# A new row order for the stacked q and k operands of a split-precision attention kernel

## The chip, the cores and the metric

The kernel runs on one core of a Trainium2 chip. The metric is the device time of one execution in microseconds (us). Engines are named as the profile names them: PE (TensorE, with its weight loads as PEld), DVE (VectorE), ACT (ScalarE), POOL (GpSimd) and SP (SyncE, which here only issues DMAs). SBUF has 128 partitions; a tile's first axis is the partition.

## The reference

One transformer block on an input of 4 batches x 512 tokens x 128 channels, in float32:

```
x = x + attention(layernorm(x))      # 16 heads of 8 channels, causal, with an ALiBi slope per head
x = x + moe_like_ffn(layernorm(x))   # 8 experts of 128 -> 256 -> 128 with exact GELU, all summed, one gate per token
scores = q k^T / sqrt(8) + slope_h * key_position ; masked above the diagonal ; softmax ; times v ; projection
gate   = from the top softmax value of RMS-normed logits of 8 experts
```

## The kernel before, in words

Every float32 product that needs full accuracy is split: an operand is written as a high part (rounded to the matmul's type fp32r) plus a low part, and three products are added (high x high, high x low, low x high). For the scores the three terms are not three matmuls. They are stacked along the contraction axis, which is the partition axis: one matmul contracts over 128 partitions that hold the q and k rows of all three terms, of four heads at once (a *quad* q = 0 to 3 chooses which head's rows of k are not zero), and besides them the ALiBi term and minus the row maximum.

- `q_stack` (two copies, by batch parity) is 128 partitions x 4 sets x 512 tokens; `k_stack` is 128 partitions x 4 sets x 4 quads x 512 tokens. In the tile of quad q only the k rows of that quad hold data; the other data rows must be zero.
- Before the change, the row of depth d (0 to 7), quad q and term g (0 to 2) is partition `16*d + 4*q + g`, and every fourth partition (`... + 3`) is a constant row: ALiBi high and low part for d = 4 and 5, and the two parts of minus the maximum for d = 6 and 7.
- The stacks are first filled by ACT over all 128 partitions: `q_constants` (4 instructions for each copy) and `k_constants` (4 instructions for each half of the sets). This writes the constants and the zeros together. Then DMAs lay the data rows over it: `load_q` on SP (three DMAs of 256 KB: term 0 and 1 from `q_hi`, term 2 from `q_lo`), `load_k` on SP (8 DMAs of 32 KB for each half, from `k_hi`), `load_k_low` on POOL (4 DMAs of 32 KB for each half, from `k_lo`), and `load_max` on SP (two DMAs of 8 KB for each set, from `m_hi` and `m_lo`).

Work of the start, in program order of each engine (line numbers are those of the profile):

- DVE: statistics of batch 0 (L958, L961), the inverse square root by Newton's steps (L330, L331, then three times L334, L335, L336), the normalised x (`xn`, L967, four instructions), then the split of its transpose, `q_full` (L1011), `k_full` (L1019), v, and the first set's 12 maxima (L1047).
- POOL: `zeros` (L488), the two masks (L490, L492), a wait for the attention weights, their split (L431, L433), the memset of `v_ones` (L496) and its ones (L449), `q_lo` and `k_lo` (L444), and the DMAs of `k_lo` (L324).
- ACT: a wait for the constants, `q_constants(0)` (L598), `k_constants(0)` (L603), `q_hi` and `k_hi` (L594), `k_constants(1)`, `q_constants(1)`.
- PE: transpose (L684), projections (L673 to L675), maxima (L720), then the scores for the exponential (L742, mask L748).
- SP: input DMAs, `load_q(0)`, 16 DMAs of `load_k` for batch 0 (L324), w_proj, w2 (L404), x_res, x_in, then `load_max(0, 0)` (L387).

After that a hand-written plan of 16 places for each of the 16 (batch, set) pairs interleaves on PE the scores for the exponentials, the maxima of a later set, P x V (L767), the next batch's projections and the previous batch's FFN (L673 to L675, L835). The q and k stacks of the next batch are loaded during set 2 of a batch, and the first maxima of that batch run at the start of set 3.

Of the kernel before, what the change touches and what calls it, by code (L numbers as in the profile page):

```python
# [49 lines left out]

ROW_D, ROW_Q, CONST_TERM = 16, 4, 3
ALIBI_D, MAX_D = 4, 6
MAX_ROWS = MAX_D * ROW_D + CONST_TERM

# [44 lines left out]
def block_kernel(nc, x, w_attn, w_proj, w1, w2, columns, rows, consts, out):  # L99
# [20 lines left out]
    with ExitStack() as ctx:  # L120
# [120 lines left out]
        mask_ready = sem("mask_ready")  # L241
        q_const = sem("q_const")
        k_const = sem("k_const")
        v_filled = sem("v_filled")
# [76 lines left out]
        def send_k(queue, part, half, g, q, loaded):  # L321

            rows = QR * q + half * QR // 2
            queue.dma_start(k_stack[ROW_Q * q + g::ROW_D, 2 * half:2 * half + 2, q, :].bitcast(F32),  # L324
                            part[rows:rows + QR // 2, :].bitcast(F32)).then_inc(loaded, 16)
# [21 lines left out]
        def _(sp):  # L347
# [10 lines left out]
            def load_q(b):  # L358

                if b >= 2:  # L360
                    sp.wait_ge(e_filled, UNITS * SETS * (b - 1))
                    sp.dma_start(q_stack[b % 2][MAX_ROWS:MAX_ROWS + 2 * ROW_D - CONST_TERM:ROW_Q, :, :].bitcast(F32),
                                 zeros[0:2 * QUADS * SETS, :]).then_inc(q_loaded, 16)
                if b < 2:
                    sp.wait_ge(q_const, SETS * (b + 1))
                for g, part in ((0, 0), (1, 0), (2, 1)):
                    sp.wait_ge(q_split, 2 * b + part + 1)
                    sp.dma_start(q_stack[b % 2][g::ROW_Q, :, :].bitcast(F32),
                                 (q_hi, q_lo)[part][:].bitcast(F32)).then_inc(q_loaded, 16)

            def load_k(b, half):


                if b == 0:
                    sp.wait_ge(k_const, QUADS * (half + 1))
                else:

                    sp.wait_ge(e_filled, UNITS * (SETS * (b - 1) + 2 * half + 2))
                sp.wait_ge(k_split, 2 * b + 1)
                for q in range(QUADS):  # L380
                    for g in (0, 2):
                        send_k(sp, k_hi, half, g, q, k_loaded[half][q])

            def load_max(b, s):
                sp.wait_ge(m_ready, SETS * b + s + 1)
                for r, part in ((MAX_ROWS, m_hi), (MAX_ROWS + ROW_D, m_lo)):
                    sp.dma_start(q_stack[b % 2][r:r + ROW_D - CONST_TERM:ROW_Q, s, :].bitcast(F32),  # L387
                                 part[:].bitcast(F32)).then_inc(m_loaded, 16)
# [39 lines left out]
        def _(pool):  # L428
# [22 lines left out]
            def load_k_low(b, half):  # L451

                if b == 0:
                    pool.wait_ge(k_const, QUADS * (half + 1))
                else:

                    pool.wait_ge(e_filled, UNITS * (SETS * (b - 1) + 2 * half + 2))
# [22 lines left out]
            def norm_logits(b):  # L480
# [11 lines left out]
            pool.affine_select(out=score_mask[:], in_=zeros[:, 0:P], compare_op=ALU.is_ge, fill=MASKED_SCORE, base=0,  # L492
                               pattern=[[1, P]], channel_multiplier=-1).then_inc(mask_ready, 1)
            pool.wait_ge(wa_loaded, 16)
            split(w_attn_sb[:], w_attn_hi[:], w_attn_lo[:], wa_split, 0)
            settle(pool.memset(v_ones[0][:], 0.0))  # L496
            for e in range(2):
                set_ones(v_ones[0], e)
            split_low(0, 1)
            split_low(0, 0)  # L500
# [37 lines left out]
        def _(act):  # L538
# [57 lines left out]
            def q_constants(i):  # L596
                for s in range(SETS):
                    act.activation(q_stack[i][:, s, :], zeros[:], ACT.Identity,  # L598
                                   bias=cst[:, C_QUERY + s:C_QUERY + s + 1]).then_inc(q_const, 1)

            def k_constants(half):
                for q in range(QUADS):
                    act.activation(k_stack[:, 2 * half:2 * half + 2, q, :],  # L603
                                   cst[:, C_KEY:C_KEY + T].unsqueeze(1).to_broadcast([P, 2, T]),
                                   ACT.Copy, scale=cst[:, C_QUAD + q:C_QUAD + q + 1]).then_inc(k_const, 1)

# [610 lines left out]
def constants(H, T):  # L1217
# [7 lines left out]
    slopes = (2.0 ** (-(8.0 / H) * np.arange(1, H + 1))).astype(np.float32)  # L1225
    high = (slopes.view(np.uint32) & np.uint32(0xFFFFF000)).view(np.float32)
    for q in range(QUADS):
        heads = slice(QUADS * q, QUADS * q + SETS)
        alibi = [ROW_D * d + ROW_Q * q + CONST_TERM for d in range(ALIBI_D, MAX_D)]
        maxima = [ROW_D * d + ROW_Q * q + CONST_TERM for d in range(MAX_D, 8)]  # L1230
        c[alibi, C_KEY:C_KEY + T] = np.arange(T)
        c[maxima, C_KEY:C_KEY + T] = 1.0
        c[alibi[0], C_QUERY:C_QUERY + SETS] = high[heads]
        c[alibi[1], C_QUERY:C_QUERY + SETS] = (slopes - high)[heads]
        c[alibi + maxima, C_QUAD + q] = 1.0
    return c


def qk_order(a):
# [4 lines left out]
    q, k, v = np.split(a.reshape(-1, 3 * P), 3, 1)  # L1244
    q = q.reshape(-1, QUADS, 4, 8).transpose(0, 3, 1, 2)
    k = k.reshape(-1, QUADS, 2, 2, 8).swapaxes(-1, -2)
# [33 lines left out]
```

## Time and profile before

| | |
|---|---|
| time of the runs shown | 324.70, 325.04, 325.35 us (median 325.04) |
| the profiled execution | 324.70 us, of which the trace spans 322.9 us |
| PE busy | 290.8 us (90% of the span) |
| DVE, ACT busy | 191.2 us (59%), 193.5 us (60%) |
| POOL busy | 77.1 us (24%) |
| mean granted TensorE clock | 0.966 of full speed |

The trace is one profiled execution. Busy time is the time in which an engine runs instructions; register, branch, semaphore and DMA-issuing instructions are not counted. Spans on POOL are rough. The chain of waits is followed back from the last instruction to what released each one; where an instruction waits for several semaphores, the profile names the one that came last by its own records.

### The profile page before, as it was taken

The page shows a single profiled execution, that of the slowest core. Times are in us where ns is not written, and L with a number is a line of the kernel's source. Part 1 is how long each engine was busy: PE and PEld are TensorE (multiplying, and loading weights), DVE is VectorE, ACT ScalarE, POOL GpSimd, SP SyncE. Part 2 cuts the span into 40 slices and gives each one's busy share as a digit, 9 for nine tenths or more (in the row PEclk, how much of TensorE's full clock was granted, in tenths as well). Part 3 has the DMA queues.
Part 4 walks back from the last instruction along what each step waited for, and adds up shares of the span by engine and source line. Part 5 has one row for each costly group of instructions (what it writes and reads, how often), then busy time and mean ns, then how long its engine had stood idle before and what let it go on. Part 6 is the DMA issues. An engine that isn't in the chain of part 4 may idle for free.

```text
span 322.9 us, 5507 instructions
## 1 busy us (share of the span) xinstructions
PE 290.8 (90%) x1784; PEld 190.5 (59%) x1784; DVE 191.2 (59%) x787; ACT 193.5 (60%) x322; POOL 77.1 (24%) x211
## 2 busy tenths in 40 slices
PE   0448599999969999999999999999999999999993
PEld 0345366666646676667666676657567655655651
DVE  5528479778777758554777785647776711451011
ACT  0980245466357568758567397767587786525362
POOL 6079212420233055002321172020300500000120
PEclk9985599999999999999999999999999999999999
DMA  7243400130210013003100140011001000000101
GB/s 188 92 142 88 172 4 0 26 129 2 74 47 0 0 37 125 3 0 88 31 3 2 35 130 31 2 32 51 3 3 37 0 4 0 0 2 2 31 0 32
DMA packets 12380, 13.29 MB, mean 41 GB/s; under 512 B 2048, under 2 KB 9088, under 8 KB 12096
## 3 DMA queue, kind: packets, MB, share of 16 engines
q1 hardware_dynamic: 11328, 11.90, 12.1%
q0 software_dynamic: 1024, 1.05, 1.5%
q8 instruction: 14, 0.23, 0.3%
q14 instruction: 14, 0.11, 0.1%
HBM read 5.21 MB, written 1.05 MB: 19 GB/s over the span
## 4 chain that ended last, share of the span: by engine, by line
PE 81%; DVE 11%; ACT 3%; DMA 2%; issue 2%; SPq 0%; DVEq 0%; ACTq 0%
PE ffn_bank L835 17%; PE a_ring L742 12%; PE v_ring L720 11%; PE pv_bank L767 11%; PE a_ring L673 5%; PE a_ring L748 5%; PE a_ring L675 4%; PE a_ring L674 4%; DVE unused L1047 4%; DMA q_stack<-m_lo 1%; PE v_ring L673 1%; PE v_ring L796 1%; ACT k_stack L603 1%; PE v_ring L675 1%; PE v_ring L674 1%
## 5 line engine op out<-in xcount | busy, mean ns | idle before, releaser
L1047 DVE CUSTOM_DVE_ANT_0 unused<-v_ring,cst 128x512 bf16<-128x512 f32 (+3 forms) x256 | 112.1, 487 | 52.2 <-PE v_ring L720 47.6
L553 ACT ACTIVATE probs<-a_ring 128x512 f32<-128x512 f32 (+1 forms) x192 | 92.3, 526 | 69.3 <-PE a_ring L748 68.2
L720 PE MATMUL v_ring<-k_stack,q_stack 128*128 128x512 f32 (+3 forms) x256 | 88.5, 417 | 6.3 <-ACT k_stack L603 4.1
L742 PE MATMUL a_ring<-q_stack,k_stack 128*128 128x512 f32 (+3 forms) x256 | 76.3, 357 | 3.1 <-DMA q_stack<-m_lo 3.1
L835 PE MATMUL ffn_bank<-hidden,w_sb 128*128 128x512 f32 x128 | 66.3, 602 | 1.1 <-ACT ffn_T L579 0.8
L720 PEld LDWEIGHTS v_ring<-k_stack,q_stack 128*128 128x128 f32 x256 | 48.6, 206 | 26.5 <-issue 15.8
L570 ACT ACTIVATE hidden<-a_ring,cols_sb 128x512 f32<-128x512 f32 x64 | 43.4, 688 | 32.5 <-PE a_ring L675 32.0
L742 PEld LDWEIGHTS a_ring<-q_stack,k_stack 128*128 128x128 f32 x256 | 46.2, 195 | 10.5 <-issue 6.7
L748 PE MATMUL a_ring<-score_mask,ident_bf 128*128 128x128 bf16 (+1 forms) x192 | 47.8, 250 | 0.0
L767 PE MATMUL pv_bank<-probs,v_ones 128*32 128x256 f32 (+3 forms) x512 | 42.3, 440 | 0.0
L673 PE MATMUL a_ring<-zT_hi,w_hi 128*128 128x512 f32 x64 | 33.0, 515 | 0.8 <-DVEq L953 0.8
L748 PEld LDWEIGHTS a_ring<-score_mask,ident_bf 128*128 128x128 bf16 x192 | 18.6, 97 | 20.4 <-issue 13.1
L324 POOL DMA_DIRECT2D k_stack<-k_lo x32 | 18.1, 568 | 52.2 <-PE a_ring L748 51.5
L675 PE MATMUL a_ring<-zT_hi,w_lo 128*128 128x512 f32 x64 | 25.2, 394 | 0.0
L674 PE MATMUL a_ring<-zT_lo,w_hi 128*128 128x512 f32 x64 | 25.1, 393 | 0.0
L835 PEld LDWEIGHTS ffn_bank<-hidden,w_sb 128*128 128x128 f32 x128 | 21.5, 192 | 5.9 <-ACT hidden L570 3.1
L1047 DVE DVE_READ_ACCUMULATOR2_ANT row_max<- 128x1 f32 x256 | 21.3, 83 | 0.0
L673 PEld LDWEIGHTS a_ring<-zT_hi,w_hi 128*128 128x128 f32 x64 | 12.1, 188 | 11.3 <-issue 7.1
L767 PEld LDWEIGHTS pv_bank<-probs,v_ones 128*32 128x32 f32 x512 | 12.3, 109 | 9.8 <-issue 6.5
L330 POOL TENSOR_SCALAR var<-mean_square 128x4 f32<-128x4 f32 x4 | 0.8, 188 | 69.4 <-DVE mean_square L1113 69.2
L570 ACT ACT_TABLE_LOAD x13 | 16.7, 1283 | 0.2
L674 PEld LDWEIGHTS a_ring<-zT_lo,w_hi 128*128 128x128 f32 x64 | 12.1, 189 | 4.9 <-issue 3.6
(107 smaller groups left out, 289.6 us busy)
## 6 DMA issues: line engine op xcount, KB each, us to landing
q_stack<-q_hi SPq DMA_DIRECT2D x8, 256.0 KB
k_stack<-k_hi SPq DMA_DIRECT2D x64, 32.0 KB
x_in<-x SPq DMA_DIRECT2D x4, 256.0 KB, 3.9
hidden<-w SPq DMA_DIRECT2D x1, 1024.0 KB, 8.4
q_stack<-q_lo SPq DMA_DIRECT2D x4, 256.0 KB
k_stack<-k_lo POOLq DMA_DIRECT2D x32, 32.0 KB, 2.0
w_sb<-w SPq DMA_DIRECT2D x1, 1024.0 KB, 5.2
x_res<-x SPq DMA_DIRECT2D x4, 256.0 KB, 3.6
```

Of the source, the lines that this page charges most:

```text
L324: queue.dma_start(k_stack[ROW_Q * q + g::ROW_D, 2 * half:2 * half + 2, q, :].bitcast(F32), part[rows:rows + QR // 2, :].bitcast(F32)).then ...
L553: act.activation(probs[:, n % 2, q, KIND_AT[kind]:KIND_AT[kind] + cols], a_bank()[:, 0:cols], ACT.Exp).then_inc(e_freed, 1)
L570: act.activation(hidden[:, n % HB, :], a_bank()[:], ACT.Gelu, bias=b1_cols[:, m:m + 1]).then_inc(g_freed, 1)
L673: pe.matmul(dst, lhs[0], rhs[0], start=True, stop=False)
L674: pe.matmul(dst, lhs[0], rhs[1], start=False, stop=False)
L675: return pe.matmul(dst, lhs[1], rhs[0], start=False, stop=True)
L720: last = pe.matmul(dst[:, at:at + P * (n + 1)], q_stack[b % 2][:, s, n * P:(n + 1) * P], k_stack[:, s, q, 0:P * (n + 1)], start=True, stop ...
L742: pe.matmul(dst[:, at:at + P * (TB - j)], k_stack[:, s, q, j * P:(j + 1) * P], q_stack[b % 2][:, s, j * P:T], start=(at == 0), stop=False, ...
L748: pe.matmul(diagonal, ident_bf[:], score_mask[:].unsqueeze(1).to_broadcast([P, blocks, P]), start=False, stop=True, skip_group_check=True) ...
L767: last = pe.matmul(pv_bank[QR * q:QR * (q + 1), j * P:T], v_ones[b % 2][:, j, s, q, :], probs[:, n % 2, q, at:at + cols], start=(s % 2 == ...
L835: pe.matmul(ffn_bank[:], w2_sb[:, m, :], hidden[:, n % HB, :], start=(m == 0), stop=(m == NT - 1)).then_inc(ffn2_done, 1)
L1047: ins = dve.tensor_tensor_reduce(unused[:, (uses[0] - 1) % V_BANKS, at:at + cols], bank_[:, at:at + cols], cst[:, C_MASK + T - cols:C_MASK ...
```

## The change

The rows of the stacks get another order. A data row is now partition `32*g + 8*q + d`: each term g has 32 partitions in a row, and all constants are in the partitions 96 to 127 (ALiBi high in 96 to 99, low in 100 to 103, minus the maximum in 104 to 107 and 108 to 111, one for each quad; 112 to 127 stay zero). From this follow the other edits:

- `q_constants` and `k_constants` on ACT write partitions 96 to 127 alone, with the same number of instructions and of columns.
- The zeros of `k_stack` in partitions 0 to 95 come from two new POOL memsets of 4096 columns each, counted by a new semaphore `k_zeros`. The first stands after the two masks, ahead of the wait for the attention weights; the second after the ones of `v_ones[0]`, ahead of `q_lo` and `k_lo`. The loads of k for batch 0 wait for `k_zeros` in place of `k_const`.
- `load_q` no longer waits for `q_const` in batches 0 and 1.
- The destinations of the DMAs change from strided to adjacent partitions: for q 32 adjacent partitions instead of every fourth, for k 8 adjacent instead of every sixteenth, for the maxima 4 adjacent instead of every fourth, for the zeros of the maxima rows 8 adjacent instead of every fourth. Number and size of the DMAs are as before.
- The column order of q in the weights (made on the host) follows.

```diff
-ROW_D, ROW_Q, CONST_TERM = 16, 4, 3
-ALIBI_D, MAX_D = 4, 6
-MAX_ROWS = MAX_D * ROW_D + CONST_TERM
+CONST_ROWS = 96
+ALIBI_ROWS, MAX_ROWS = 96, 104
...
         def send_k(queue, part, half, g, q, loaded):
-            queue.dma_start(k_stack[ROW_Q * q + g::ROW_D, 2 * half:2 * half + 2, q, :].bitcast(F32),
+            queue.dma_start(k_stack[QR * g + q * D:QR * g + (q + 1) * D, 2 * half:2 * half + 2, q, :].bitcast(F32),
                             part[rows:rows + QR // 2, :].bitcast(F32)).then_inc(loaded, 16)
...
             def load_q(b):
                 if b >= 2:
                     sp.wait_ge(e_filled, UNITS * SETS * (b - 1))
-                    sp.dma_start(q_stack[b % 2][MAX_ROWS:MAX_ROWS + 2 * ROW_D - CONST_TERM:ROW_Q, :, :].bitcast(F32),
+                    sp.dma_start(q_stack[b % 2][MAX_ROWS:MAX_ROWS + 2 * QUADS, :, :].bitcast(F32),
                                  zeros[0:2 * QUADS * SETS, :]).then_inc(q_loaded, 16)
-                if b < 2:
-                    sp.wait_ge(q_const, SETS * (b + 1))
                 for g, part in ((0, 0), (1, 0), (2, 1)):
                     sp.wait_ge(q_split, 2 * b + part + 1)
-                    sp.dma_start(q_stack[b % 2][g::ROW_Q, :, :].bitcast(F32),
+                    sp.dma_start(q_stack[b % 2][QR * g:QR * (g + 1), :, :].bitcast(F32),
                                  (q_hi, q_lo)[part][:].bitcast(F32)).then_inc(q_loaded, 16)
             def load_k(b, half):
                 if b == 0:
-                    sp.wait_ge(k_const, QUADS * (half + 1))
+                    sp.wait_ge(k_zeros, half + 1)
...
             def load_max(b, s):
-                for r, part in ((MAX_ROWS, m_hi), (MAX_ROWS + ROW_D, m_lo)):
-                    sp.dma_start(q_stack[b % 2][r:r + ROW_D - CONST_TERM:ROW_Q, s, :].bitcast(F32),
+                for r, part in ((MAX_ROWS, m_hi), (MAX_ROWS + QUADS, m_lo)):
+                    sp.dma_start(q_stack[b % 2][r:r + QUADS, s, :].bitcast(F32),
...
             def load_k_low(b, half):
                 if b == 0:
-                    pool.wait_ge(k_const, QUADS * (half + 1))
+                    pool.wait_ge(k_zeros, half + 1)
...
             pool.affine_select(out=score_mask[:], in_=zeros[:, 0:P], compare_op=ALU.is_ge, fill=MASKED_SCORE, base=0,
                                pattern=[[1, P]], channel_multiplier=-1).then_inc(mask_ready, 1)
+            pool.memset(k_stack[0:CONST_ROWS, 0:2, :, :].bitcast(F32), 0.0).then_inc(k_zeros, 1)
             pool.wait_ge(wa_loaded, 16)
             split(w_attn_sb[:], w_attn_hi[:], w_attn_lo[:], wa_split, 0)
             settle(pool.memset(v_ones[0][:], 0.0))
             for e in range(2):
                 set_ones(v_ones[0], e)
+            pool.memset(k_stack[0:CONST_ROWS, 2:4, :, :].bitcast(F32), 0.0).then_inc(k_zeros, 1)
             split_low(0, 1)
             split_low(0, 0)
...
-                    act.activation(q_stack[i][:, s, :], zeros[:], ACT.Identity,
-                                   bias=cst[:, C_QUERY + s:C_QUERY + s + 1]).then_inc(q_const, 1)
+                    act.activation(q_stack[i][CONST_ROWS:P, s, :], zeros[CONST_ROWS:P, :], ACT.Identity,
+                                   bias=cst[CONST_ROWS:P, C_QUERY + s:C_QUERY + s + 1]).then_inc(q_const, 1)
...
-                    act.activation(k_stack[:, 2 * half:2 * half + 2, q, :],
-                                   cst[:, C_KEY:C_KEY + T].unsqueeze(1).to_broadcast([P, 2, T]),
-                                   ACT.Copy, scale=cst[:, C_QUAD + q:C_QUAD + q + 1]).then_inc(k_const, 1)
+                    act.activation(k_stack[CONST_ROWS:P, 2 * half:2 * half + 2, q, :],
+                                   cst[CONST_ROWS:P, C_KEY:C_KEY + T].unsqueeze(1).to_broadcast([QR, 2, T]),
+                                   ACT.Copy, scale=cst[CONST_ROWS:P, C_QUAD + q:C_QUAD + q + 1]).then_inc(k_const, 1)
...
-    q = q.reshape(-1, QUADS, 4, 8).transpose(0, 3, 1, 2)
+    q = q.reshape(-1, QUADS, 4, 8).swapaxes(-1, -2)
```

## Rows read from the trace of the kernel before

**Rows 1.** The page, busy time and share of the span.
```profile
PE 290.8 (90%) x1784; PEld 190.5 (59%) x1784; DVE 191.2 (59%) x787; ACT 193.5 (60%) x322; POOL 77.1 (24%) x211
```

**Rows 2.** Busy time in stretches: length, PE, PEld, DVE, ACT, POOL, granted clock, DMA.
```profile
22.60:37.00 14.40, 9.74 (x24) 6.47 (x25) 10.34 (x48) 2.37 (x4) 11.47 (x12) 0.50 0.53 159
...
60.00:275.00 215.00, 211.74 (x1445) 139.78 (x1444) 141.26 (x587) 145.18 (x249) 48.45 (x151) 1.00 0.12 34
```

**Rows 3.** The chain of waits, 0 to 60 us: start, us, what.
```profile
9.88 1.12 DVE xn L967 x4
...
18.37 4.16 ACT k_stack L603 x4
...
32.44 4.43 DMA q_stack<-m_lo
...
37.00 0.77 PE a_ring L742
```

**Rows 4.** Timeline of POOL, 0 to 26 us: start, us, instruction.
```profile
0.73 0.53 POOL L488 MEMSET zeros<- 128x512 f32 x1 [0.29 <-POOLq L1273]
...
1.75 0.29 POOL L492 TENSOR_SCALAR_AFFINE_SELECT score_mask<-zeros 128x128 bf16<-128x128 f32 x1
4.16 0.50 POOL L431 CAST w_attn_hi<-w_attn_sb 128x384 fp32r<-128x384 f32 x1 [2.12 <-DMA w_attn_sb<-w_attn]
4.75 0.99 POOL L433 TENSOR_TENSOR w_attn_lo<-w_attn_sb,w_attn_hi 128x384 fp32r<-128x384 f32 x1
5.68 1.81 POOL L496 MEMSET v_ones<- 128x2048 f32 x1
7.55 0.58 POOL L449 MEMSET v_ones<- 128x256 f32 x2
...
17.16 1.28 POOL L444 TENSOR_TENSOR q_lo<-q_full,q_hi 128x512 fp32r<-128x512 f32 x1 [9.03 <-ACT q_hi L594]
...
20.35 4.68 POOL L324 DMA_DIRECT2D k_stack<-k_lo  x8 [0.64 <-POOL k_lo L444]
```

**Rows 5.** Timeline of DVE, 4.99 to 7.89 us.
```profile
4.99 2.53 DVE L330 TENSOR_SCALAR rt<-mv 128x4 f32<-128x4 f32 x1
7.55 0.34 DVE L331 TENSOR_SCALAR rstd<-rt 128x4 int32<-128x4 int32 x1
```

**Rows 6.** DVE lines: duration ns min/median/max, first and last start us.
```profile
L330 DVE TENSOR_SCALAR rt<-mv x2: 171/1350/2528, 5.0 to 282.5; 128x4 f32<-128x4 f32 x2
...
L331 DVE TENSOR_SCALAR rstd<-rt x2: 169/252/336, 7.5 to 282.7; 128x4 int32<-128x4 int32 x2
...
L334 DVE SCALAR_TENSOR_TENSOR rt<-rstd x6: 161/162/164, 7.9 to 284.1; 128x4 f32<-128x4 f32 x6
...
L967 DVE TENSOR_SCALAR xn<-x_in,mv,rstd x16: 340/343/346, 9.9 to 173.8; 128x128 f32<-128x128 f32 x16
...
L1136 DVE SCALAR_TENSOR_TENSOR result<-v_ring,gate,x x16: 340/342/353, 181.6 to 319.8; 128x128 f32<-128x128 f32 x16
```

**Rows 7.** Timeline of ACT, 11 to 17 us.
```profile
11.25 4.25 ACT L603 ACTIVATE k_stack<-cst 128x1024 fp32r<-128x1024 f32 x4
16.46 0.63 ACT L594 ACTIVATE q_hi<-q_full 128x512 fp32r<-128x512 f32 x1 [0.96 <-DVEq L1013]
```

**Rows 8.** Timeline of SP, then a DMA issue of the page (last: us to landing).
```profile
19.21 10.33 SPq L324 DMA_DIRECT2D k_stack<-k_hi  x16
...
30.07 0.43 SPq L404 DMA_DIRECT2D w_sb<-w  x1
...
k_stack<-k_lo POOLq DMA_DIRECT2D x32, 32.0 KB, 2.0
```

**Rows 9.** Batch 2: two stretches (columns of rows 2), then PE's first maxima.
```profile
125.00:126.00 1.00, 1.00 (x14) 0.55 (x12) 0.76 (x6) 1.00 (x3) 0.92 (x3) 1.00 1.00 373
126.00:127.00 1.00, 1.00 (x13) 0.46 (x6) 0.92 (x3) 0.30 (x2) 0.72 (x1) 1.00 0.04 12
...
128.78 0.74 PE L720 MATMUL v_ring<-k_stack,q_stack 128*128 128x512 f32 x3
```

More of the change, by code:

```diff
@@ L242, in block_kernel @@
         q_const = sem("q_const")
+        k_zeros = sem("k_zeros")
         k_const = sem("k_const")
@@ L1226, in constants @@
     high = (slopes.view(np.uint32) & np.uint32(0xFFFFF000)).view(np.float32)
+    c[ALIBI_ROWS:MAX_ROWS, C_KEY:C_KEY + T] = np.arange(T)
+    c[MAX_ROWS:MAX_ROWS + 2 * QUADS, C_KEY:C_KEY + T] = 1.0
     for q in range(QUADS):
         heads = slice(QUADS * q, QUADS * q + SETS)
[L1229 to L1235, printed above, removed]
+        c[ALIBI_ROWS + q, C_QUERY:C_QUERY + SETS] = high[heads]
+        c[ALIBI_ROWS + QUADS + q, C_QUERY:C_QUERY + SETS] = (slopes - high)[heads]
+        c[CONST_ROWS + q:P:QUADS, C_QUAD + q] = 1.0
     return c
```

## The prediction

> **What bounds the kernel now.** I read the page first, then busy time by stretches, the chain of waits, and the timelines of the first 40 us. PE is busy 90% of the span [rows 1], and from 60 to 275 us it is busy 211.74 of 215.00 us at full clock [rows 2]: no other engine can shorten or lengthen that part unless it makes PE wait. The start is different. Between 22.6 and 37 us PE is busy 9.74 of 14.40 us at half clock [rows 2], and the chain there runs over other engines: `xn` on DVE until 11.00, the projections, ACT's split of q and k, the loads of the stacks, the maxima, and the DMA of `m_lo` that lands ahead of the first exponential's matmul at 37.00 [rows 3]. So a delay or gain on this opening chain moves the whole rest, one for one, and one in the steady part counts only beyond the slack that a load has there.
>
> **The chain of the opening, closer.** `q_hi` starts on ACT at 16.46, after 0.96 us of idling for DVE's `q_full`; ACT's constants were done at 15.50 [rows 7]. From it follow the issue of q, then 16 k DMAs on SP from 19.21 over 10.33 us, then w2 at 30.07 [rows 8], with x_res and x_in behind it, and `m_lo`, which needs 4.43 us [rows 3] where a 32 KB DMA of k needs 2.0 [rows 8]. It stands behind that bulk in the queues; against 2.0 us this is 2.4 us of slack for the maxima, and none for SP's sequence. SP's sequence begins with `q_hi`. Hence a shift of `xn` reaches 37.00 undiminished, while a gain is capped at 0.96 us by ACT.
>
> **ACT's edits: nothing.** The constants are written with the same instructions and columns, to 32 partitions instead of 128. No row shows such an activation on fewer partitions; DVE and ACT rows scale with columns, so I take 0 for it. If it were shorter it would buy nothing, since ACT already idles 0.96 us before `q_hi`. The chain names ACT's `k_constants(1)` (18.37 to 22.53) [rows 3] as what released the first maxima, but by the code PE waits only for the first four `k_const` there, which ended at 15.50 [rows 7]. What comes at that time is the DMA of `k_lo`: issued at 20.35 [rows 4], 2.0 us to landing [rows 8]. The removed wait on `q_const` was met at about 11.3, when `q_constants(0)` ended, and the wait on `k_const` at 15.50, both before `q_hi`. Removing them gains 0.
>
> **POOL's new memsets.** A memset of 512 columns took 0.53 us and one of 2048 columns 1.81 [rows 4], which is 0.83 ns a column; 4096 columns make 1.81 + 2048 x 0.83 ns = 3.51 us. The first starts when the score mask ends, at 2.0, and ends at 5.5. The split of the weights, which began at 4.16, then begins at 5.5, 1.3 us late; the `v_ones` memset ends at 8.8 instead of 7.49, the ones at 9.4 instead of 8.13. The second new memset runs from 9.4 to 12.9. For POOL itself all this is hidden: it idled 9.03 us before `q_lo` at 17.16 [rows 4], and the two take 7.0; the split weights, ready at 7.1 instead of 5.7, are wanted only behind `xn`, which ends at 11.00 [rows 3]. If that cover were gone `q_lo` would be late, and with it `k_lo` and the first maxima.
>
> **What the memsets do to DVE.** This is the step on which the sum rests. L330 is an operation on 4 columns. At 282.5 us, with POOL idle, it takes 171 ns; at 4.99 it takes 2528 ns [rows 6], and ends at 7.52, 0.03 us after POOL's `v_ones` memset (5.68 to 7.49) [rows 4, 5]. L331, begun at 7.55 together with the memsets of the ones, takes 336 instead of 169 ns [rows 5, 6], about to the end of the first of the two. The other form, L334, shows 161 to 164 ns in all six cases, one of them at 7.92 beside the second of those memsets [rows 6]. So a TENSOR_SCALAR with SBUF on both sides stands still while POOL runs a long operation, even a memset that reads nothing. `xn` is four TENSOR_SCALARs of this kind, and no row shows it beside POOL: today it starts at 9.88, after POOL has gone idle at 8.13 [rows 3, 4].
>
> The Trainium skill, page "SBUF — State Buffer", section "Who interferes with whom", has DVE share one pair of SBUF ports with GpSimd as an exclusive lock that `tensor_scalar` may take in its two-port mode; L330's 2528 against 171 ns [rows 6] agrees, and by that rule `xn` is held as well.
>
> With the change: L330 asks at 4.99 and is let in when the first new memset ends, 5.5, or after the CAST behind it, 6.0. L331 and nine Newton steps follow. Today it is 9.88 - 7.52 = 2.36 us from L330's end to `xn`; so `xn` asks at 8.0 to 8.4. Whether L334 to L336 are held by POOL's TENSOR_TENSOR (0.99 us) no row shows; that bounds them between 0 and 1.0, and I take 0.6. It does not matter for the end: `xn` asks between 8.0 and 9.4, while POOL has the `v_ones` memset, the ones and then the second new memset back to back until 12.9. As L331 got in between the two memsets of the ones, one to three of the four parts may get in earlier; the last cannot. I take two held parts: the first ends at about 12.95, the other 0.26 later (the pitch (1.12 - 0.34)/3), with some 0.1 for POOL's own delay by the parts that got in: 13.3, against 11.00 today [rows 3]. **The term is +2.3 us**, bounds +2.1 (one part held) to +3.0 (below). Behind `xn` waits all of PE's start, then `q_full`, ACT's `q_hi`, and SP.
>
> **The DMA destinations.** Same count, same bytes, same issue. How fast 32 or 8 adjacent partitions are written no row shows: lower bound 0; upper bound, the q load doubled. In batch 2 the q traffic flows at 373 GB/s until about 126.0, and the first maxima are at 128.78 [rows 9]: 2.7 us of slack for a load that takes about 2.1 us (768 KB at 373 GB/s), so even twice the time fits. At the start, 2.1 us more on q delays the first maxima by 2.1 at most, and their 2.4 us of slack cover it. Uncovered is only `m_lo`'s own flight, at the end of the opening; a quarter more of the 2.0 us of rows 8 would be 0.5. I take 0 for the whole, the value of every part that has slack, and 0.5 as the upper end.
>
> The skill's same page, section "Door 1: The DMA port swizzle", has 32 adjacent partitions reach 8 of 16 ports, 218 GB/s at best; an estimate from that page is 768 KB / 218 GB/s = 3.6 us instead of 2.1, which the slack of rows 9 also covers. It thus speaks against the change but adds nothing to the sum; by it the 8 KB of `m_lo` on a single port would cost 0.3 us.
>
> **Sum.** The profiled execution took 324.70 us (span 322.9, 1.8 around it); 324.70 + 2.3 = 327.0. The median of the runs is 0.34 above it, so the forecast for a median is 325.04 + 2.3 = 327.3.
>
> **Rivals.**
> - *Deeper hold, 328.0.* L330 gets in only at 6.0, and L331 comes behind POOL's split and then the memset of `v_ones`, as L330 does today at 4.99 to 7.52 [rows 5]. Then it ends at 8.85, `xn` asks at 10.8, and all four parts run after 12.9: end 14.0, +3.0. For it: today's L330 was not let in between POOL's TENSOR_TENSOR and the memset. Against: L331 was let in between two memsets. 20%.
> - *`xn` isn't held: faster, 324.1.* `xn` takes 343 ns, as does L1136 with 342 ns, which reads PSUM and could not use a second SBUF port [rows 6]; perhaps `xn` with its two scalars per partition does not take the contended form either. Then the earlier release of L330 (5.5 or 6.0 in place of 7.49) carries through: `xn` asks at about 9.0 with 1.0 us of hold in the Newton steps, and ends at 10.1: -0.9, near the cap of 0.96. It decides when the four `xn` parts show 340 ns beside the memset. 16%. If L331 is caught as above and `xn` is free, `xn` ends at 12.0, +1.0, 326.0: 8%.
> - *Destinations slow after all, 328.5.* The adjacent partitions more than double the loads, and the first maxima of batches 1 to 3 wait some 0.4 us each on top of the forecast. The slack of rows 9 speaks against it. 8%.
> - *Nothing visible, 325.0.* The holds of before were something else (a late weight transfer, say), or the delay of `xn` is made up before 37.00 by slack I do not see. 7%.
>
> The forecast itself has 41%, as two held parts and one term decide it. Within 0.2% is 0.65 us, about what a measurement of this kernel can tell from no change. Faster by more than that: most of the 16%, 0.15. Same: the 7% and the edges of the neighbours, 0.12. Slower: 0.73. The range takes in the deeper hold and part of slow destinations above, and reaches down into the free `xn`: 324.4 to 328.7.
>
> **What would show it.** L330 ends near 5.5 or 6.0. Two memsets of 3.5 us on POOL, the second ending at about 12.9. `xn` ends 13.2 to 13.4 with parts far over 343 ns. `q_hi` at 18.8, w2 at 32.4, the first L742 at 39.3, and from there the old durations. First maxima of batches 1 to 3 without a wait. The prediction is wrong if `xn` shows 340 ns each beside the memset, if `q_hi` starts at 16.5 or earlier, or if PE waits in the steady part for q or k.

## The result, and the profile after

The changed kernel took 338.65 us (median of 4 runs, 336.1 to 339.36) beside 325.2 us for the kernel before (4 runs): ratio 1.04, 95% interval 1.0343 to 1.0457. Forecast were 327.3 us, range 324.4 to 328.7. The sign was right by luck: the size missed by a factor of six, and the term on which the forecast stood has the other sign. The profiled execution took 340.44 us, 1.8 above the median of the runs; its trace spans 338.6 us, 15.7 more than that of the kernel before, where the medians are 13.45 us apart.

The page, busy time and share of the span, and in 40 slices the busy tenths of PE and its granted clock:

```profile
PE 298.2 (88%) x1784; PEld 195.5 (58%) x1784; DVE 190.0 (56%) x787; ACT 194.1 (57%) x322; POOL 84.5 (25%) x213
...
PE   0617899969979999699999996999999999998993
...
PEclk9999999996999999799999999799999999999999
```

DVE and ACT do the same work as in [rows 1], POOL has 7.4 us more, and PE is busy 7.4 us longer with the same instructions. The clock has three new dips, in slices 10, 17 and 26, each in or right behind a slice in which PE is less busy (9, 17, 25). The low clock that the kernel before shows in slices 4 and 5 is missing from this record, but not from the work: the L748 of 128 columns take 330 ns between 38 and 41 us in both traces, and 230 at 100 us. Those of 256 columns still take 440 ns at 43.34 us here, and 280 from 41.57 on in the kernel before.

Waits of PE (in total, times, longest), three lines:

```profile
PE v_ring L720 <- DMA k_stack<-k_lo: 8.4, 1, 8.4
...
PE v_ring L720 <- DMA q_stack<-q_lo: 5.4, 2, 2.7
...
PE v_ring L720 <- issue: 2.7, 1, 2.7
```

The first is in the opening; before, that wait was 4.1 us. The other three are new. The timeline of PE puts them at the first maxima of batches 1, 2 and 3:

```profile
76.06 1.19 PE L720 MATMUL v_ring<-k_stack,q_stack 128*128 128x512 f32 x3 [2.72 <-issue]
...
138.65 0.74 PE L720 MATMUL v_ring<-k_stack,q_stack 128*128 128x512 f32 x3 [2.66 <-DMA q_stack<-q_lo]
...
211.73 1.10 PE L720 MATMUL v_ring<-k_stack,q_stack 128*128 128x512 f32 x3 [2.70 <-DMA q_stack<-q_lo]
```

The middle one answers to 128.78 in [rows 9], which had no wait. What PE waited for shows in stretches of batch 2 (columns of [rows 2]; the last is GB/s, the one before it the DMA engines' busy share):

```profile
133.00:134.00 1.00, 1.00 (x12) 0.33 (x5) 0.78 (x3) 0.44 (x2) 0.86 (x1) 1.00 1.06 131
134.00:135.00 1.00, 1.00 (x14) 0.85 (x16) 0.72 (x3) 0.60 (x2) 0.00 (x0) 1.00 1.09 131
...
136.00:137.00 1.00, 0.00 (x0) 0.00 (x0) 0.00 (x0) 0.74 (x1) 0.00 (x0) 1.00 0.94 107
137.00:138.00 1.00, 0.00 (x0) 0.00 (x0) 0.00 (x0) 0.00 (x0) 0.00 (x0) 1.00 0.18 18
```

The same q load that flowed at 373 GB/s in [rows 9] flows at 131, with the DMA engines just as busy: they spend the time, and move a third of the bytes in it. Behind the stall of batch 1 the clock is half:

```profile
73.30:76.00 2.70, 0.04 (x4) 0.00 (x0) 0.06 (x1) 0.00 (x0) 0.00 (x0) 0.88 0.48 58
76.00:78.00 2.00, 1.94 (x11) 1.04 (x11) 1.13 (x5) 0.00 (x0) 0.00 (x0) 0.50 0.00 0
...
80.00:82.00 2.00, 2.00 (x8) 1.39 (x8) 1.07 (x6) 1.31 (x3) 0.00 (x0) 0.50 0.00 0
82.00:84.00 2.00, 2.00 (x14) 1.55 (x14) 1.61 (x7) 1.58 (x4) 0.00 (x0) 0.95 0.00 0
```

PE had been at 2.4 GHz, stood still for 2.7 us, fell to 1.2 GHz near the end of the stall, and got the full clock back some 6 us after it had work again. Behind the other two stalls the half clock is shorter, 3.4 us each (140.2 to 143.6 and 211.9 to 215.3); behind that of batch 2 it begins 1.5 us after PE has work again:

```profile
139.00:141.00 2.00, 2.00 (x14) 1.30 (x13) 1.39 (x6) 0.00 (x0) 0.00 (x0) 0.80 0.00 0
141.00:143.00 2.00, 2.00 (x6) 1.54 (x5) 0.00 (x0) 1.08 (x2) 0.00 (x0) 0.50 0.00 0
143.00:145.00 2.00, 2.00 (x9) 1.58 (x9) 0.34 (x1) 1.43 (x3) 0.00 (x0) 0.84 0.00 0
```

**Where 15.7 us of span went**, measured from marks that both traces have. PE reaches the first maxima of batch 1 at 73.34 instead of 71.25: 2.1 us, of which 1.05 are the later first L742 (38.05 instead of 37.00) and the rest a stretch at half speed that ends later. The three stalls are 2.72 + 2.66 + 2.70 = 8.1 us. The stretches between them are longer by 2.4 us (76.06 to 135.99, against 71.25 to 128.78), 1.7 us (138.65 to 209.03, against 128.78 to 197.50) and 1.5 us (211.73 to the end, against 197.50 to the end). 2.1 + 8.1 + 5.5 = 15.7.

### The profile page after: what moved, and what is told of

The parts are those of the page before. It is cut to its first block, busy times and chain, and to the rows that moved or that the text cites. A ratio compares the mean times of both kernels' runs of the same rounds, so it can differ in the third digit from the quotient of the medians.

```text
span 338.6 us, 5507 instructions
## 1 busy us (share of the span) xinstructions
PE 298.2 (88%) x1784; PEld 195.5 (58%) x1784; DVE 190.0 (56%) x787; ACT 194.1 (57%) x322; POOL 84.5 (25%) x213
## 3 DMA queue, kind: packets, MB, share of 16 engines
q0 software_dynamic: 1024, 1.05, 1.6%
HBM read 5.21 MB, written 1.05 MB: 18 GB/s over the span
## 4 chain that ended last, share of the span: by engine, by line
PE 73%; DVE 9%; DMA 8%; ACT 4%; issue 3%; SPq 1%; POOL 1%; DVEq 0%; ACTq 0%; POOLq 0%
PE ffn_bank L835 16%; PE v_ring L720 11%; PE a_ring L742 11%; PE pv_bank L767 10%; PE a_ring L673 5%; PE a_ring L675 4%; PE a_ring L674 4%; PE a_ring L748 4%; DVE unused L1047 4%; DMA q_stack<-q_lo 4%; DMA k_stack<-k_lo 2%; DMA cst<-consts 2%; PE v_ring L796 1%; ACT k_stack L603 1%; PE v_ring L729 1%
## 5 line engine op out<-in xcount | busy, mean ns | idle before, releaser
L720 PE MATMUL v_ring<-k_stack,q_stack 128*128 128x512 f32 (+3 forms) x256 | 90.5, 426 | 18.5 <-DMA k_stack<-k_lo 8.4
L742 PE MATMUL a_ring<-q_stack,k_stack 128*128 128x512 f32 (+3 forms) x256 | 77.7, 364 | 0.4 <-DMA q_stack<-m_lo 0.4
L720 PEld LDWEIGHTS v_ring<-k_stack,q_stack 128*128 128x128 f32 x256 | 50.2, 213 | 39.2 <-issue 21.7
L742 PEld LDWEIGHTS a_ring<-q_stack,k_stack 128*128 128x128 f32 x256 | 47.3, 199 | 7.9 <-issue 4.0
L748 PE MATMUL a_ring<-score_mask,ident_bf 128*128 128x128 bf16 (+1 forms) x192 | 48.5, 254 | 0.0
L767 PE MATMUL pv_bank<-probs,v_ones 128*32 128x256 f32 (+3 forms) x512 | 43.2, 447 | 0.0
L673 PE MATMUL a_ring<-zT_hi,w_hi 128*128 128x512 f32 x64 | 33.9, 529 | 0.8 <-DVEq L953 0.8
L748 PEld LDWEIGHTS a_ring<-score_mask,ident_bf 128*128 128x128 bf16 x192 | 18.9, 99 | 21.1 <-issue 14.1
L675 PE MATMUL a_ring<-zT_hi,w_lo 128*128 128x512 f32 x64 | 26.1, 408 | 0.0
L674 PE MATMUL a_ring<-zT_lo,w_hi 128*128 128x512 f32 x64 | 26.1, 408 | 0.0
L330 POOL TENSOR_SCALAR var<-mean_square 128x4 f32<-128x4 f32 x4 | 0.8, 189 | 69.3 <-DVE mean_square L1113 69.2
```

Of the source, the lines that this page charges most:

```text
L673: pe.matmul(dst, lhs[0], rhs[0], start=True, stop=False)
L674: pe.matmul(dst, lhs[0], rhs[1], start=False, stop=False)
L675: return pe.matmul(dst, lhs[1], rhs[0], start=False, stop=True)
L720: last = pe.matmul(dst[:, at:at + P * (n + 1)], q_stack[b % 2][:, s, n * P:(n + 1) * P], k_stack[:, s, q, 0:P * (n + 1)], start=True, stop ...
L742: pe.matmul(dst[:, at:at + P * (TB - j)], k_stack[:, s, q, j * P:(j + 1) * P], q_stack[b % 2][:, s, j * P:T], start=(at == 0), stop=False, ...
L748: pe.matmul(diagonal, ident_bf[:], score_mask[:].unsqueeze(1).to_broadcast([P, blocks, P]), start=False, stop=True, skip_group_check=True) ...
```

## The experiments

All times below stand beside runs of the kernel before on the same chip: 324.37 us (13 runs) for the first four kernels; 324.44 (14 runs) for q ahead of k, stride 2 within a half, stride 3, and the first kernel with two edits in the opening; 324.34 (21 runs) for stride 2 across partition 64 and the last three. Waits, marks and rates are those of each kernel's one profiled execution.

### Which part of the change costs the time

**Only the q destinations.** In the kernel before:

```diff
-sp.dma_start(q_stack[b % 2][g::ROW_Q, :, :]...
+sp.dma_start(q_stack[b % 2][QR * g:QR * (g + 1), :, :]...
```

> The kernel before, with one edit: the three q DMAs of a batch write 32 adjacent partitions each (32g to 32g+31) instead of every fourth. The q and k rows then no longer match, so the scores are not the reference's; instructions, sizes and waits are those of before. Theory (the q destinations are the cause): PE waits for q_lo ahead of the first maxima of batches 1 to 3, about 2.7 us each, then a stretch at half clock behind each wait, and the time is 337 to 340 us (the opening has no earlier release of DVE, so 1 to 2 us above the changed kernel is possible). Rival (the k or maxima destinations, or POOL's memsets): 325 to 327 us and no such waits.

333.78 us, ratio 1.0287 (1.0254 to 1.032). The three waits are there (2.7, 2.0 and 1.5 us), and the clock dips behind the first of them alone. It is the largest part, though 3 us below the range that was expected. The waits of batches 2 and 3 are shorter than in the changed kernel; k and the zeros still go out at their old pace here, which would shorten them, but the wait of batch 1 is as long as in the changed kernel, so that this alone is not the reason.

**Only the k destinations.**

```diff
-queue.dma_start(k_stack[ROW_Q * q + g::ROW_D, 2 * half:2 * half + 2, q, :]...
+queue.dma_start(k_stack[QR * g + q * D:QR * g + (q + 1) * D, 2 * half:2 * half + 2, q, :]...
```

> The kernel before, with one edit: the k DMAs write 8 adjacent partitions instead of every sixteenth. The scores are not the reference's. Theory (q destinations): within 1.5 us of before, 325 to 326.5; SP's issue of 8 k DMAs goes from 5.1 to 5.7 us as in the changed kernel, which shifts the q load by 0.6 us and stays inside its 2.5 us of slack. Rival (k destinations): over 330 us, with waits for k ahead of the first maxima.

326.32 us, ratio 1.0053 (1.0032 to 1.0074): 1.95 us, a little over the 1.5 that were expected. In the profiled execution, whose span is 2.4 us longer, all of it is there when PE reaches the first maxima of batch 1 (73.61 instead of 71.25), and from there on the stretches are those of before. The first L742 starts at 38.44 instead of 37.00, after a wait for `m_lo`; the rest comes behind it, where the half clock ends at 44.9 instead of 41.5. The issue on SP takes longer. Two lines of SP's k issues, of the kernel before and of the changed kernel (min/median/max ns):

```profile
L324 SPq DMA_DIRECT2D k_stack<-k_hi x64: 587/587/740, 19.2 to 219.1; - x64
```

```profile
L324 SPq DMA_DIRECT2D k_stack<-k_hi x64: 659/672/809, 18.1 to 235.4; - x64
```

85 ns more for each of 16 DMAs are 1.4 us ahead of w2 in the opening, and 0.6 us ahead of q in every batch. The prediction had "same issue".

**The maxima rows and the zeros on top of q.**

```diff
-for r, part in ((MAX_ROWS, m_hi), (MAX_ROWS + ROW_D, m_lo)):
-    sp.dma_start(q_stack[b % 2][r:r + ROW_D - CONST_TERM:ROW_Q, s, :]...
+for r, part in ((104, m_hi), (108, m_lo)):      # the zeros likewise, 104:112; q as in the first run
+    sp.dma_start(q_stack[b % 2][r:r + QUADS, s, :]...
```

> The kernel before, with the q destinations of the first run and besides them the maxima rows (and their zeros in batches 2 and 3) on adjacent partitions 104 to 111; the exponential has a scale of 0.001 so that it stays finite on rows that do not match, the scores are not the reference's. Against the run with q alone: theory, the maxima rows cost nothing in the steady part (they have slack) and at most 0.3 us once in the opening; the zeros of 64 KB ahead of q in batches 2 and 3 may add up to 1 us to each of these waits. Rival (maxima rows matter): 3 us or more above the run with q alone.

335.59 us, ratio 1.0338 (1.0303 to 1.0374), 1.8 us above the run with q alone, though the times of the two overlap (334.47 to 336.89, and 332.86 to 335.4). The waits for `q_lo` in batches 2 and 3 go from 3.5 to 4.4 us together, as expected for the zeros, while that of batch 1 is 2.1 instead of 2.7; nothing waits for the maxima rows in the steady part. The clock dips behind two of the stalls here and behind one with q alone, which makes more of the difference than the waits do.

**Everything but the destinations.**

```diff
 # the changed kernel, with
+queue.dma_start(k_stack[4 * q + g::16, 2 * half:2 * half + 2, q, :]...
+sp.dma_start(q_stack[b % 2][g::4, :, :]...
+sp.dma_start(q_stack[b % 2][r:r + 13:4, s, :]...      # r = 99 and 115
```

> The changed kernel with all DMA destinations strided as before (and the waits on the constants back that this needs; ACT fills all 128 partitions of q_stack; scale 0.001 in the exponential; scores not the reference's): what is left of the change is POOL's two memsets, the narrower constants of k_stack and the later work of POOL. Theory: DVE is released early and xn ends near 9.8 us instead of 11.0, q_hi starts 1.1 us earlier, no waits in the steady part: 323.5 to 324.5 us. Rival (POOL's memsets or the narrower constants hurt): 326 us or more.

323.72 us, ratio 0.9986 (0.9967 to 1.0005), as expected: the two memsets on POOL cost nothing. The first L742 starts at 35.83, 1.2 us earlier than before.

Against the kernel before, q alone is +9.4 us, k +1.95, the maxima rows and zeros +1.8, the rest -0.65: 12.5 us of the 13.45 measured. The clock does not dip behind every stall, and a dip is worth 1.5 to 2.4 us (below), so the parts of this sum are no firmer than that.

### Is it the lateness of q, and nothing else

```diff
 if s == 2 and b + 1 < B:
-    load_k(b + 1, 0)
-    load_q(b + 1)
+    load_q(b + 1)
+    load_k(b + 1, 0)
```

> The changed kernel with one edit: in set 2 of a batch SP issues the next batch's q loads ahead of its k loads. Data, destinations and output are those of the changed kernel. Theory (the slow q load ends 2.7 us too late for the first maxima of the next batch, and the half clock behind each stall is a consequence): q starts about 5 us earlier and is done before it is wanted, the three waits of 2.7 us and the half clock behind them are gone, only the opening's loss stays: 326 to 329 us. Rival (adjacent destinations cost something that is not waiting, for example slower matmuls or a clock that falls for another reason): 333 us or more with the waits gone.

327.29 us, ratio 1.0077 (1.0045 to 1.0108). Data, destinations and the slow rate are those of the changed kernel; only the order of issue differs, and 11.4 us are back. Its waits of PE, and its clock:

```profile
PE v_ring L720 <- DMA k_stack<-k_lo: 9.5, 1, 9.5
...
PE v_ring L720 <- issue: 1.1, 1, 1.1
...
PEclk9975589999999999999999999999999999999998
```

One wait of 1.1 us is left in the steady part, and after the opening no dip of the clock. That wait isn't for q, whose last semaphore update comes at 72.29, but for the k that now stand behind it: the last of quad 0 comes at 73.80, and PE goes on at 74.00. So adjacent destinations do not slow PE, and the half clock was a consequence of the stalls. The two profiled executions are 12.9 us apart in span: 7.0 are stall (8.1 - 1.1), 5.5 are the stretches between the first maxima, which are those of before again (57.6, 68.7 and 125.4 us), and 0.4 lie ahead of batch 1.

The traces of the other kernels say the same of the stretches. From the first maxima of one batch to PE's arrival at those of the next, or to the end, a stretch without half clock is within 0.11 us of before in all of them, one with half clock 1.5 to 2.4 us longer.

### What makes the destinations slow

The traces give the rate. The question was whether the partitions are slow as neighbours or by where they lie. First a stride of 2 inside one half of the partitions, in the kernel before:

```diff
-sp.dma_start(q_stack[b % 2][g::ROW_Q, :, :]...
+sp.dma_start(q_stack[b % 2][(0, 1, 64)[g]:(0, 1, 64)[g] + 63:2, :, :]...
```

> The kernel before with the q destinations on every second partition (terms 0 and 1 in partitions 0 to 63, term 2 in 64 to 126); the scores are not the reference's. The question is what makes 32 adjacent partitions slow: that they are neighbours, or that they reach only half of SBUF's ports. If the number of ports decides (32 partitions with stride 2 within one half reach as few as 32 adjacent ones): q traffic at about 124 GB/s as with adjacent partitions, 333 to 335 us. If being neighbours decides: 375 GB/s and 324 to 325 us. A rate between, near 218 GB/s: q takes 3.6 us, no waits in the steady part, 324 to 326 us.

334.22 us (331.35 to 335.33; the profiled execution is the fastest of them), ratio 1.0287 (1.0225 to 1.0349), the same as with adjacent partitions, and the same rate. Two stretches of batch 1:

```profile
68.00:69.00 1.00, 1.00 (x11) 0.27 (x4) 0.23 (x2) 0.48 (x2) 0.00 (x0) 1.00 1.08 133
69.00:70.00 1.00, 1.00 (x14) 0.85 (x13) 0.71 (x3) 0.55 (x2) 0.00 (x0) 1.00 1.08 131
```

Being neighbours is not the cause. Next, a row order with stride 3 over partitions 0 to 95, whose rows of q and k match and which lies in both halves (22 rows in the lower, 10 in the upper):

```diff
 # the changed kernel, data row 3*(8q+d)+g
-sp.dma_start(q_stack[b % 2][QR * g:QR * (g + 1), :, :]...
+sp.dma_start(q_stack[b % 2][g:g + 94:3, :, :]...
```

> The changed kernel with data rows at partition 3*(8q+d)+g: constants stay in 96 to 127, the memsets and ACT's writes stay as changed, and each q DMA writes every third partition of 0 to 95. The output is the reference's. Theory (spread of the q destinations): q traffic well above 124 GB/s, no or short waits ahead of the first maxima, and the earlier release of DVE kept: 323.5 to 326 us. Rival (anything short of the full spread over 128 partitions is slow): 330 us or more.

325.79 us, ratio 1.0044 (1.0028 to 1.006). The q traffic flows at 201 to 332 GB/s, and PE waits 0.3 us for it in all. Of the 1.3 us of loss, 0.85 are there when PE reaches the first maxima of batch 1: `q_hi` starts 1.2 us earlier than before, but the 16 k DMAs take SP 11.58 us instead of 10.33, so that `m_lo` goes out at 32.41 instead of 32.44. Last, stride 2 again, but across partition 64:

```diff
 # the changed kernel, terms 0 and 1 in 32 to 95 with stride 2, term 2 in 0 to 31
+first, step = ((32, 2), (33, 2), (0, 1))[g]
+sp.dma_start(q_stack[b % 2][first:first + step * 31 + 1:step, :, :]...
```

> The changed kernel with another row order: terms 0 and 1 interleaved in partitions 32 to 95 (each q DMA writes 32 partitions with stride 2 that lie half below and half above partition 64), term 2 in 0 to 31; constants as changed, output as the reference. The stride of 2 is that of the run that flowed at 131 GB/s within one half. Theory (the number of SBUF ports reached sets the rate; a stride of 2 across the boundary reaches as many as the layout of before): the first two q DMAs flow at about 375 GB/s and the third at about 130, the whole q load takes 3.4 us, no waits of over 0.5 us ahead of the first maxima: 323.5 to 326 us. Rival (the stride, or a span below 128 partitions, is what is slow): all three flow at 130 GB/s and the time is 334 us or more.

328.12 us, ratio 1.0118 (1.0077 to 1.0158), in batch 1:

```profile
68.00:69.00 1.00, 1.00 (x12) 0.77 (x14) 1.00 (x7) 0.87 (x3) 0.00 (x0) 1.00 1.01 336
69.00:70.00 1.00, 1.00 (x11) 0.21 (x3) 0.29 (x2) 0.54 (x2) 0.00 (x0) 1.00 1.04 238
70.00:71.00 1.00, 1.00 (x11) 0.89 (x9) 0.65 (x3) 0.49 (x2) 0.00 (x0) 1.00 1.21 182
```

The rival (all at 130 GB/s) is out: the same stride is fast across the boundary and slow within a half. The theory holds for the direction only. The rate isn't 375 for two thirds and 130 for one, but falls from 336 over 238 to 182, the last with term 2 in it, which lies in one half; the load takes 3.6 us, close to the 3.4 that were expected, and yet PE waits 0.8 to 0.9 us in each batch, so that the time is above the expected range. The reason lies in how the slack has to be read, which is told below.

The Trainium skill, page "SBUF — State Buffer", section "Door 1: The DMA port swizzle", has partitions 0 to 63 share 8 ports and 64 to 127 the other 8; the order of the measured rates (373 over all, 336 falling to 182 across the boundary, 131 within a half) agrees with it. Its figure for 8 ports, 218 GB/s, doesn't: one half of the partitions gave 131 GB/s here, a third of the full rate and not half. What takes the rest was not found; no run tells the writes of the load from its reads.

### The opening

**Two edits at once**: POOL sets `v_ones` behind DVE's inverse square root, and w2 goes behind the first maxima rows.

```diff
+            pool.wait_ge(x_rstd_ready, 1)
             settle(pool.memset(v_ones[0][:], 0.0))
...
-            sp.dma_start(w2_sb[:], w2).then_inc(w2_loaded, 16)
...
             load_max(0, 0)
+            sp.dma_start(w2_sb[:], w2).then_inc(w2_loaded, 16)
```

> The kernel before with two edits in the opening: POOL waits for DVE's inverse square root before it sets v_ones (so L330 isn't held by that memset), and SP loads w2 behind the first maxima rows instead of ahead of x_res. Output as the reference. Theory (the opening is carried one for one): the first gives 1.0 us (capped by ACT's constants at 15.5 us), the second up to 2.4 us as m_lo no longer waits behind 1 MB: 321 to 323 us. Rival (the opening's gains are lost later): 324 us or more.

321.46 us, ratio 0.9905 (0.9876 to 0.9934), as expected. Its trace also shows the hold that the prediction expected of `xn` and the changed kernel escaped. POOL and DVE in this run:

```profile
7.94 1.80 POOL L497 MEMSET v_ones<- 128x2048 f32 x1 [2.11 <-DVEq L982]
...
5.06 0.80 DVE L330 TENSOR_SCALAR rt<-mv 128x4 f32<-128x4 f32 x1
...
8.05 2.50 DVE L968 TENSOR_SCALAR xn<-x_in,mv,rstd 128x128 f32<-128x128 f32 x4 [0.23 <-DVEq L982]
```

`xn` asks 0.11 us after the memset has begun, and takes 2.50 us instead of 1.11. A TENSOR_SCALAR with two scalars per partition is thus held like L330.

**Only `v_ones`, now behind `xn`.**

```diff
+            pool.wait_ge(xn_ready, 1)
             settle(pool.memset(v_ones[0][:], 0.0))
```

> The kernel before with one edit: POOL sets v_ones only when xn is done, so that no long memset stands beside DVE's inverse square root and xn. Theory (a long POOL operation holds TENSOR_SCALARs with SBUF on both sides; in the run that waited for the inverse square root alone xn took 2.50 us beside the memset, as against 1.11): L330 ends near 5.9, xn takes 1.11 us and ends near 9.2, q_hi starts at 15.5 behind ACT's constants, 1.0 us earlier than before: 323.2 to 324.0 us. Rival (the hold is not POOL's): xn stays at 2.5 us or L330 at its old end, 324.4 us.

323.78 us, 0.56 us below before; the ratio, 0.9984 (0.9965 to 1.0004), does not exclude no change. In the trace `xn` takes 1.12 us from 8.16, `q_hi` starts at 14.95 right behind ACT's constants, and the first of the exponential's matmuls (L743 here) is at 35.50 instead of 37.00. That execution is the fastest of the ten (322.91 us), and ACT's constants could start 0.46 us earlier in it than in the kernel before, as the DMA of `cst` landed at 7.03 instead of 7.49; so 1.5 us is more than the edit gives.

**Only w2.**

```diff
-            sp.dma_start(w2_sb[:], w2).then_inc(w2_loaded, 16)
...
             load_max(0, 0)
+            sp.dma_start(w2_sb[:], w2).then_inc(w2_loaded, 16)
```

> The kernel before with one edit: SP issues the load of w2 (1 MB) behind the first maxima rows. Theory (m_lo stands behind the bulk in the queues, 4.4 us of flight where 1.8 to 2.0 are enough): the first L742 starts 2.3 us earlier: 322 to 322.7 us. Rival (w2 is then missed, or the queues are not what holds m_lo): 324 us or more.

322.17 us, ratio 0.9934 (0.9915 to 0.9954), as expected. The DMA in the chain, against 4.43 in [rows 3]:

```profile
32.50 1.77 DMA q_stack<-m_lo
34.40 0.77 PE a_ring L742
```

**Both.**

> The kernel before with the two edits of the last two runs together; output as the reference. Theory: the gains add, as both lie one behind the other on the opening's chain: 321 to 321.8 us, a little below the run with the shorter wait (321.46). Rival (one of them hides the other): 322.5 us or more.

321.55 us, ratio 0.9914 (0.9882 to 0.9945). The times agree with gains that add (0.56 + 2.17 = 2.73, measured 2.79), though 0.56 alone is not clear of no change; the first L743 is at 33.24. This and the first version of the pair are the fastest found, 2.8 to 3.0 us below the kernel before; which of the two is better can't be told (321.55 and 321.46).

## Why the prediction failed, step by step

**What bounds the kernel: right.** The opening is carried to the end, and a steady load counts beyond its slack. The profiles of the opening's runs show the one, the stalls show the other.

**ACT's edits and the removed waits: right.** The narrower activations take the same time (medians 706 ns before, 699 after for L598), and nothing waits less.

**POOL's new memsets: right.** 3.50 us from 1.99, and 3.69 from 9.52 (forecast 3.51 each, the second from 9.4). POOL's `q_lo` was not late.

**What the memsets do to DVE: the mechanism was right, its use on `xn` failed.** DVE in the changed kernel:

```profile
5.18 0.34 DVE L330 TENSOR_SCALAR rt<-mv 128x4 f32<-128x4 f32 x1
...
5.55 0.41 DVE L331 TENSOR_SCALAR rstd<-rt 128x4 int32<-128x4 int32 x1
...
6.20 0.84 DVE L335 TENSOR_TENSOR rt<-rt 128x4 f32<-128x4 f32 x1
...
8.65 1.11 DVE L967 TENSOR_SCALAR xn<-x_in,mv,rstd 128x128 f32<-128x128 f32 x4 [0.23 <-DVEq L981]
```

L330 ends at 5.52, 0.03 us after the first new memset (5.49), against 7.52 in [rows 5]. L335 is held by POOL's TENSOR_TENSOR (6.03 to 7.03), 0.84 instead of 0.16 us; I had taken 0.6 in place of the 0.7 that this is. What failed here is "one to three of the four parts may get in earlier; the last cannot". `xn` asked at 8.65, 0.12 us before the `v_ones` memset ended at 8.77, and its parts then took turns with the two short memsets of the ones: 347, 484, 414 and 341 ns. POOL paid (the ones 0.75 instead of 0.58 us, the long memset 3.69 instead of 3.50), and `xn` ended at 9.76, before the long memset had a hold on it. The term was +2.3 us; it measured -1.24, of which -1.13 reached `q_hi` (15.33 against 16.46), which now starts right behind ACT's constants, the cap that the prediction had named. That `xn` meets this gap is a matter of 0.1 us, and it met it in every trace with the two memsets. The rival that `xn` is free hit that size, 0.9, for a reason that is not the one: `xn` does take the contended form, as 2.50 us beside a long memset show, but came to a gap.

The Trainium skill, page "SBUF — State Buffer", section "Who interferes with whom", also has a DVE instruction with two SBUF inputs contend with a GpSimd one that reads SBUF, and not with one that only writes; L335 agrees with both halves, 845 ns beside TENSOR_TENSOR and 161 to 162 beside the `v_ones` memset. The prediction left that step open.

**The DMA destinations: this is the step that failed and decided the result.** The prediction had "I take 0 for the whole, the value of every part that has slack". The runs showed 8.1 us of stalls ahead of the first maxima of batches 1 to 3, and 5.5 us more in the stretches at half clock behind them. The term was mis-sized three times over.

- *The duration.* The upper bound was "the q load doubled". In batch 1 the q load's packets run from 69.2 to 74.7 us, 5.4 instead of 2.2 us. A bound for something that no row shows was set at a round factor; the real factor was 2.5.
- *The slack.* I read 2.7 us from the end of the traffic (about 126.0) to the first maxima (128.78) [rows 9]. But PE starts only when the load's semaphore, the counter by which its DMAs report that they are done, has come. In the kernel before, the last semaphore update of the q load came at 126.63 in batch 2, and in batch 1 at 69.19, 0.3 us after the last bytes (68.89) and 2.06 us before the first maxima (71.25): 2.1 us of slack and not 2.7. In the changed kernel the update comes at 75.97, 1.3 us after the last bytes (74.68), and PE goes on at 76.06. From the first issue to the last update the load takes 7.97 us instead of 3.73, 4.24 more where the packets alone show 3.2. And PE reaches the maxima 5.34 us after that first issue instead of 5.79, as the k DMAs ahead of q take SP longer. 4.24 + 0.45 - 2.06 is 2.63, with 0.09 from the update to PE's start 2.72, the stall of batch 1. The kernel with terms 0 and 1 across the boundary gives the same: 6.06 us, 2.33 more, and 5.29 to the maxima, so 2.33 + 0.50 - 2.06 + 0.09 = 0.86, its wait in batch 1.
- *The price of a stall.* It was counted as its own length. 1.2 GHz behind each of them, for 3.4 to 6 us of work, added 1.5 to 2.4 us.

In the opening the first maxima start at 26.33 instead of 22.63, although `q_hi` was 1.13 us earlier: `k_lo`, issued at 19.30, stands behind the slow q load and needs 6.8 us to land instead of 2.0 (with the k destinations alone changed, the first maxima start at 23.02). `m_lo` is issued at 35.99 instead of 32.44, but no longer stands behind w2 and needs 1.93 us instead of 4.43, so the first L742 came 1.05 us late. The 2.4 us of slack that the prediction gave the maxima were there.

**The rivals.** "Destinations slow after all" named the right mechanism and got 8%, with 0.4 us a batch; each batch cost 2.7 and the clock behind it. The rule of the Trainium skill on the ports (page "SBUF — State Buffer", section "Door 1: The DMA port swizzle") stood in the prediction with an estimate of 3.6 us for the load, which flowed for 5.4; it pointed the right way, and I let the slack, misread, cover it.

**What stays open.** Why one half of the partitions takes only 131 GB/s; why the semaphore of the slow load comes 1.3 us after its last bytes instead of 0.3; why the clock dips behind some stalls of about 2 us and not behind others; and why each k issue costs SP 85 ns more. Adjacency is not the reason for that last one, as the k DMAs with stride 3 take as long (median 671 ns), and the q issues, likewise changed, stay at about 0.6 us (medians 594 and 605 ns before, 596 and 612 after).

## What to carry to other kernels

The slack of a load is counted from its semaphore, not from where its bytes stop flowing: here 2.1 us and not 2.7. And a load that gets slower can need more time behind its last bytes too, 1.3 us here instead of 0.3. A row order that is tidier for the engines is a DMA layout as well; a destination of 32 partitions should cross partition 64, or the load should be issued early enough to be slow. And where PE is the bound, a stall can cost more than its length: taking away 7.0 us of stalls gave back 11.4 us here by the medians.

## What the runs showed of the hardware that was not expected

- A DMA to 32 partitions within one half of SBUF flowed at 131 GB/s, with stride 1 or 2, against 373 into every fourth of all 128; with stride 3 over partitions 0 to 95, 201 to 332. The DMA engines' busy share was 1.0 or more in each case, so this share does not tell a fast load from a slow one.
- Of nine stalls of PE of 1.95 to 2.72 us in four traces, seven were followed by 1.2 GHz, for 3.4 us of work in five cases and some 6 in two; of the shorter ones, four of 1.1 to 1.7 us and three of 0.8 to 0.9, none was.
- When DVE's parts come to short POOL operations, the two take turns (484 and 414 ns for parts of 341, 0.75 for 0.58 us on POOL); beside one long memset DVE stands still to its end.
